# A chained maximum for attention scores, with GpSimd joining its two ends

### What does this kernel compute?

```python
q = _fq_sym(q, axis=-1)
k = _fq_sym(k, axis=-1)
v = _fq_sym(v, axis=2)
attn = jnp.einsum('bhqd,bhkd->bhqk', q, k)
attn = jax.nn.softmax(attn.astype(jnp.float32), axis=-1)
attn = _fq_unsigned(attn, axis=-1)      # scale is the row's maximum / 255
out = jnp.einsum('bhqk,bhkd->bhqd', attn, v)
```

### What does the change do?

The copy of piece c (c from 2 on) starts its running maximum from the result of piece c - 2, read from SBUF as a second scalar operand, and waits for that result. The last two of the seven results then hold the maximum of the head between them. GpSimd takes the larger of the two, times the negated scale `nsq`, and adds the constant in a second instruction. VectorE's reduction of each head is gone; only the last head keeps one, over two values. One small instruction on VectorE makes `nsq` early in the kernel.

```diff
             def make_bias(u):
 
                 j = u % 2
-                pool.wait_ge(max_ready, u + 1)
-                pool.tensor_scalar(bias[:, j:j + 1], nmax[:, j:j + 1], sq[:, u:u + 1], LN255, ALU.mult, ALU.add).then_inc(bias_ready, 1)
+                pool.wait_ge(copied, NSC * (u + 1))
+                pool.tensor_scalar(top2[:, j:j + 1], smax[:, j, NSC - 2:NSC - 1], smax[:, j, NSC - 1:NSC], nsq[:, u:u + 1],
+                                   ALU.max, ALU.mult).then_inc(top_ready, 1)
+                pool.wait_ge(top_ready, u + 1)
+                pool.tensor_scalar(bias[:, j:j + 1], top2[:, j:j + 1], 1.0, LN255, ALU.mult, ALU.add).then_inc(bias_ready, 1)
...
                     q.then(nc.vector.tensor_scalar(sq[:, :], qmax, 0.25 / 127.0, QMIN, ALU.mult, ALU.max))
+                    q.then(nc.vector.tensor_scalar(nsq[:, :], sq[:, :], -1.0, None, ALU.mult))
...
                 for c, (a, w) in enumerate(SCS):
                     dve.wait_ge(scored, NSC * u + c + 1)
-                    nc.vector.tensor_scalar(s[:, j, a:a + w], ps[:, piece_buffer(u, c), 0:w], 1.0, None,
+                    before = None
+                    if c >= 2:
+                        before = smax[:, j, c - 2:c - 1]
+                        dve.wait_ge(copied, NSC * u + c - 1)
+                    nc.vector.tensor_scalar(s[:, j, a:a + w], ps[:, piece_buffer(u, c), 0:w], 1.0, before,
                                             ALU.mult, ALU.max, accum_out=smax[:, j, c:c + 1]).then_inc(copied, 1)
-                dve.wait_ge(copied, NSC * (u + 1))
-                nc.vector.tensor_reduce(nmax[:, j:j + 1], smax[:, j, :], AX.X, ALU.max, negate=True).then_inc(max_ready, 1)
-            dve.wait_ge(max_ready, H)
+            dve.wait_ge(copied, NSC * H)
+            nc.vector.tensor_reduce(nmax[:, 1:2], smax[:, 1, NSC - 2:NSC], AX.X, ALU.max, negate=True).then_inc(max_ready, 1)
+            dve.wait_ge(max_ready, 1)
             nc.vector.tensor_scalar(bias[:, 1:2], nmax[:, 1:2], sq[:, H - 1:H], LN255, ALU.mult, ALU.add).then_inc(bias_ready, 1)
```

More of the change, by code:

```diff
@@ L136, in program @@
             ("stats2", [P, 6], F32), ("mv2", [P, 2], F32), ("ln2", [P, 4], F32),
-            ("smax", [P, 2, NSC], F32), ("nmax", [P, 2], F32), ("bias", [P, 2], F32),
+            ("smax", [P, 2, NSC], F32), ("top2", [P, 2], F32), ("nsq", [P, H], F32), ("nmax", [P, 2], F32), ("bias", [P, 2], F32),
             ("sums", [P, H], F32), ("rsum", [P, H], F32), ("last_sums", [P, WG], F32),
@@ L199, in program @@
                               "last_sums"))
+        top2, nsq = kept["top2"], kept["nsq"]
         w_shared, wd_shared = ffn["w_shared"], ffn["wd_shared"]
@@ L259, in program @@
         near_in = [sem("near_in0"), sem("near_in1")]
-        scored, copied, max_ready, bias_ready, exped = (
-            sem(n) for n in ("scored", "copied", "max_ready", "bias_ready", "exped"))
+        scored, copied, max_ready, top_ready, bias_ready, exped = (
+            sem(n) for n in ("scored", "copied", "max_ready", "top_ready", "bias_ready", "exped"))
         packed, packed_taken, unpacked, weighed = (sem(n) for n in ("packed", "packed_taken", "unpacked", "weighed"))
```

### Where does the old version spend its time?

The page is one execution under the profiler, slowest core; times in us unless marked ns, Lnnn a source line. Parts: engine busy times, 40 slices in busy tenths (PEclk is TensorE's granted clock), DMA queues, the critical chain, the costliest instruction groups (busy, mean ns, idle before and its releaser), DMA issues.

```text
span 298.3 us, 6420 instructions; the slowest of 8 cores (295.5 to 298.3 us)
## 1 busy us (share of the span) xinstructions
PE 269.4 (90%) x2581; PEld 207.0 (69%) x2581; DVE 255.5 (86%) x425; ACT 211.8 (71%) x203; POOL 210.8 (71%) x167
## 2 busy tenths in 40 slices
PE   6798799999999999887788888888888899999996
PEld 6676688888888886543555555555555698888885
DVE  5589768999999889999999999999999997686631
ACT  4633314444544458899999999999999898866641
POOL 8479346777767758889988888888888994442221
PEclk9979699999999999999999999999999999999999
DMA  5899737444367434969859694455510008997000
GB/s 157 214 271 327 163 79 184 110 100 108 63 163 133 118 69 89 140 96 146 196 140 218 159 218 85 82 88 87 90 16 0 2 19 231 315 348 283 1 1 18
DMA packets 22476, 39.73 MB, mean 133 GB/s; under 512 B 4205, under 2 KB 16958, under 8 KB 21822
## 3 DMA queue, kind: packets, MB, share of 16 engines
q1 hardware_dynamic: 14336, 32.02, 46.2%
q10 hardware_dynamic: 8110, 7.29, 10.3%
HBM read 29.17 MB, written 8.32 MB: 126 GB/s over the span
## 4 chain that ended last, share of the span: by engine, by line
PE 46%; DVE 39%; ACT 5%; POOL 3%; DMA 2%; issue 2%; SPq 1%; DVEq 0%; ACTq 0%
DVE s L1174 31%; PE pt L790 5%; PE pacc L1029 5%; PE pk L86 4%; PE pk L87 4%; PE pk L88 4%; ACT e L643 4%; PE pv L86 3%; PE pv L87 3%; PE pv L88 3%; PE pgu L86 3%; PE pgu L88 2%; PE pgu L87 2%; DMA vT<-in_ctx 2%; PE pk L749 2%; POOL pT L522 2%
## 5 line engine op out<-in xcount | busy, mean ns | idle before, releaser
L1174 DVE TENSOR_SCALAR_CACHE_REDUCE s<-ps 128x1024 f32<-128x1024 f32 (+2 forms) x112 | 116.8, 1106 | 1.4 <-PE ps L868 1.3
L522 POOL TENSOR_SCALAR pT<-words 128x2048 bf16<-128x2048 uint8 (+1 forms) x56 | 87.3, 1577 | 7.9 <-ACT words L650 6.3
L643 ACT ACTIVATE e<-s,bias,sq 128x6404 uint8<-128x6404 f32 x15 | 86.0, 5731 | 1.1
L868 PE MATMUL ps<-kT,qT 128*128 128x512 bf16 (+2 forms) x208 | 61.9, 374 | 11.4 <-DVE s L1174 7.3
L464 POOL TENSOR_TENSOR kr<-kq 128x1024 f32<-128x1024 f32 (+1 forms) x13 | 25.1, 1933 | 29.7 <-DVE kq L1104 29.6
L565 ACT ACTIVATE vT<-pv,bv 128x512 f32<-128x512 f32 (+1 forms) x25 | 15.7, 676 | 40.8 <-PE pv L88 40.8
L86 PE MATMUL pk<-wkv_hi,ctx_hi 128*128 128x256 f32 x94 | 32.2, 343 | 3.7 <-POOL ctx_lo L454 2.1
L868 PEld LDWEIGHTS ps<-kT,qT 128*128 128x128 bf16 x208 | 13.6, 97 | 29.1 <-DVE s L1174 25.8
L913 PEld LDWEIGHTS po<-v,pT 128*128 128x128 bf16 (+1 forms) x832 | 26.3, 96 | 9.6 <-POOL pT L522 6.5
L549 POOL TENSOR_TENSOR act_in<-gu,share 128x256 f32<-128x256 f32 (+1 forms) x17 | 11.6, 680 | 25.6 <-PE pat L1019 20.8
L913 PE MATMUL po<-v,pT 128*128 128x16 bf16 (+1 forms) x832 | 27.9, 170 | 1.6 <-POOL pT L522 0.9
(11 more groups left out here) (203 smaller groups left out, 635.0 us busy)
## 6 DMA issues: line engine op xcount, KB each, us to landing
w<-in_experts SPq DMA_DIRECT2D x16, 768.0 KB, 12.0
kT<-kT_parts SPq DMA_DIRECT2D x13, 600.4 KB, 7.0
vT<-in_ctx SPq DMA_DIRECT2D x11, 512.0 KB, 12.8
kT_parts<-turned ACTq DMA_DIRECT2D x11, 384.0 KB, 6.1
kT_parts<-turned ACTq DMA_DIRECT2D x11, 240.0 KB, 5.1
kT<-turned SPq DMA_DIRECT2D x36, 48.0 KB, 4.5
wkv<-in_Wkv SPq DMA_DIRECT2D x2, 256.0 KB, 5.7
vT<-in_ctx SPq DMA_DIRECT2D x2, 256.0 KB, 4.8
```

Source lines behind the costliest of these rows:

```text
L522: nc.gpsimd.tensor_scalar(*unpacking(u % 2, g), 1.0, 0.0, ALU.mult, ALU.add).then_inc(unpacked, 1)
L643: nc.scalar.activation(e8[:, u % 2, :], s[:, u % 2, :], ACT.Exp, bias=bias[:, u % 2:u % 2 + 1], scale=sq[:, u:u + 1], accum_out=sums[:, u: ...
L868: mm = nc.tensor.matmul(ps[:, piece_buffer(u, c), b - a:b - a + m], qT[:, u, :], kT[:, u % NEAR, b:b + m], start=True, stop=True)
L1174: nc.vector.tensor_scalar(s[:, j, a:a + w], ps[:, piece_buffer(u, c), 0:w], 1.0, None, ALU.mult, ALU.max, accum_out=smax[:, j, c:c + 1]).t ...
```

### How fast was the old version?

| what | value |
|---|---|
| time of the kernel, median of 2 runs | 298.9 us (298.67 to 299.13) |
| span of the profiled execution, slowest core | 298.3 us (cores 295.5 to 298.3) |
| PE busy | 269.4 us, 90% |
| DVE busy | 255.5 us, 86% |
| ACT busy | 211.8 us, 71% |
| POOL busy | 210.8 us, 71% |
| DVE score copies (L1174), share of the chain that ended last | 31% |

### What happened to the run time?

New time over old: 1.0194, so slower.

| | before | after |
|---|---|---|
| time, median | 299.76 us (10 runs) | 305.59 us (11 runs) |
| ratio, with its 95% interval | | 1.0194 (1.0165 to 1.0222) |
| span of the profiled execution, slowest core | 298.3 us | 306.8 us |
| spans of the eight cores | 295.5 to 298.3 us | 299.9 to 306.8 us |

The change made the kernel slower by about 5.8 us. The forecast was 299.3 us with a range up to 300.8. The two profiled spans lie further apart than that, by 8.5 us: the profiled execution of the kernel after was its longest, 308.55 us against a median of 305.59.

The account below looks back on a forecast made before the run. VectorE's score copies were taken as the bound. The 2.9 us freed by the reduction shrank to 0.7 us gained, or 0.9 us lost with the operand; weighing the operand's cost gave plus 0.4 us: 299.3 us, range 297.4 to 300.8.

Parts of the forecast that it names:

- VectorE's copies as the bound: Score stage, 147.33 us until the last head's copies end: waits stay on VectorE's copies, heads 7.46 us apart, no gap.
- up to 0.24 us per head would be freed: End of each head on VectorE: removing the reduction frees up to 0.24 us, 2.9 us over some 12 heads.
- 55 ns per copy: Five of seven copies read their start from SBUF; if 55 ns each stay visible, they cost 0.275 us per head.
- a little less than its full size: Weight on the score copies' operand cost: somewhat likelier than not, at a little under full size, plus 0.4 us.
- all five chained copies: The five of seven score copies per head reading their start from SBUF, charged together at 0.275 us per head.
- GpSimd's second instruction: Bias at a head's end: two GpSimd instructions of about 0.27 us replace one, bias some 0.14 us later.
- loop over two heads through GpSimd: Copies, bias and GpSimd's widenings: 14.79 us, 7.40 per head without operand charge; 15.07 us, 7.53 with it.
- The strongest other case: Score stage: operand free behind the running copy, GpSimd hides its second instruction, full 0.24 us per head won, 296.0 us.

### Why was the prediction wrong?

The main cause of the measured 5.8 us is the starting value that the score copies read from SBUF. Each such copy of 1024 columns took 1280 ns instead of 1220, and four of them stand on the path of every head, which puts heads 7.70 us apart instead of 7.46. Put alone into the kernel before, with the wait that goes with it, this operand made 303.63 us of 300.00. Taken out of the changed kernel, with the waits and all else left, it gave back 4.5 of the 5.8 us by the ratios (1.0043 for 1.0194): 301.20 us against 300.00, heads 7.46 us apart. The second cause, about 0.8 us, is the small instruction that makes the negated scale `nsq`.

- **What bounds the stage.** The prediction took VectorE's copies as the bound, without a gap. That was right for the copies of 1024 columns. It was wrong for the end of a head. The last of the seven pieces of a head has 512 columns, and TensorE may only fill the buffer of the next head's first piece once the piece before the last is copied. From there to the first copy of the next head 0.85 us pass, while the short copy keeps VectorE for 0.61 us up to the reading of its accumulator. TensorE's multiplication with the values, which stands ahead of that piece in its order, did not set this: it ended 0.12 us after the short copy's start in the kernel before and just at it in the kernel after, and TensorE's load for the piece came 0.20 and 0.19 us after that start.
- **What the reduction is worth.** The prediction said that up to 0.24 us per head would be freed. This is the step that failed: the reduction lay inside those 0.85 us and its removal freed nothing. With the reduction alone taken out, the gap stayed 0.85 us, VectorE stood idle there until TensorE released it, and heads stayed 7.46 us apart. The chain of waits of the kernel before had named VectorE throughout, although two arrivals, the end of the reduction and TensorE's scores, fell together; a chain names only one of them.
- **What the operand costs.** The prediction read it from two tiny instructions, 214 and 159 ns, as 55 ns per copy, and asked whether it would stay visible in a stream. It does: 60 ns, at 1024 columns as at 512 (686 to 746 ns). The size was nearly right, although the two instructions also differed in where their input lay (SBUF and PSUM); one with constants that reads SBUF took 153 ns in the kernel before, so that made little. The prediction weighed the cost at a little less than its full size and, above all, set it against a saving that wasn't there. It also charged all five chained copies; the last one lies in TensorE's shadow, so four count: 7.46 + 4 x 0.06 = 7.70 us.
- **GpSimd's second instruction.** The prediction closed a loop over two heads through GpSimd, 7.40 us per head without and 7.53 us with the operand. That loop never set the time: with both GpSimd instructions in place and the operand gone, heads were 7.46 us apart. In the changed kernel ScalarE did wait 0.3 us for a bias on average (4.6 us over 15), and it cost nothing, as the copies were the slower side.
- **What the prediction left out.** The instruction that negates the scale was given no price. It took 1.39 us instead of 0.17, since it ended only when GpSimd's running instruction of 1.89 us did (63.84 and 63.80 us), and the stage of the keys ended 0.83 us later. That was so on all eight cores, with the two ends within 0.04 us. Alone in the kernel before, it made a ratio of 1.0043 (1.0015 to 1.0071). Made from PSUM instead, while the same GpSimd instruction ran, it took 0.17 us, and the stage of the keys was 1.0 us shorter; the changed kernel then took 303.65 us, ratio 1.0155 (1.0129 to 1.0181) in place of 1.0194 (1.0165 to 1.0222), which the times alone don't tell apart. The Trainium skill, "SBUF — State Buffer", section "Who interferes with whom", has the mechanism: VectorE and GpSimd share a pair of SBUF ports, a `tensor_scalar` that runs in a two-port mode needs it, and whoever comes second is blocked until the other's instruction ends. The trace agrees in both the end times and the change of the source; which mode the instruction ran in, it does not show.
- **The strongest other case** was put on the faster side, 296.0 us, if the operand were free. GpSimd's second instruction was hidden, as that case assumed. But the operand wasn't free, and with the operand gone from the changed kernel nothing was won either: 301.20 us against 300.00.

The sum by parts, on a core of each kernel without a head interval of 8.4 us or more: 3.59 us between the first and the last head, 0.30 us behind, 0.83 us in the stage of the keys, 4.7 us of 5.8. By cause that is 3.5 us for the starting value (what taking it out gave back there), 0.83 us for `nsq`, and 0.35 us for one longer interval. About 1 us stays open. It seems to go with the starting value: without it the time fell by about 4.5 us, 1 us more than on those cores, though the intervals leave that much room. The likely cause is TensorE's clock. Cores of the changed kernel showed stretches at its lower level of 1.2 GHz in the attention (0.95 to 0.98 mean granted clock from 150 to 235 us in five of eight, 1.00 on all eight in the kernel before, where six cores had such a stretch earlier, around 140 to 150 us). Two dummy matmuls ahead of each score piece but the first, in heads 4 to 15, kept the mean at 1.00 there and went with a span 1.3 us shorter on an average core, 300.5 for 301.8 us. But the time, that of the slowest core, fell only from 305.59 to 305.09 us, which the intervals don't tell apart, so this cause is not shown. Nor is it known what makes one interval per core 0.35 us longer. In it VectorE waits at the end of a head for TensorE's first piece, 1.21 us from the start of the short copy instead of 0.85. It was there on all cores of every kernel without the reduction per head; of the kernels that kept it, it shows once on one core of the kernel before.

### What carries over to other kernels?

An instruction that seems to sit in a bound engine's stream is worth only what is left after the next arrival: before removing it, look up when the other inputs of the following instruction are ready, above all where a short piece leaves a double buffer little time. A scalar operand from SBUF cost VectorE the same 60 ns on 512 and on 1024 columns, so it is dear in a stream of many short instructions and cheap once: five operands to save one small reduction were a bad trade. A tiny `tensor_scalar` from SBUF to SBUF can be held until GpSimd's running instruction ends, 1.39 us here; the same value made from PSUM took 0.17 us.

### What did the runs show of the hardware?

- A VectorE copy with accumulator from PSUM takes 60 ns longer with its starting value in SBUF than with a constant: 1280 for 1220 ns at 1024 columns, and the copies of a stream start 1.20 to 1.21 us apart instead of 1.14 to 1.15, so nothing of it is hidden behind the running copy. At 512 columns it is 746 for 686 ns. A wait on a semaphore that is already up added nothing (1220 ns and 7.46 us per head with the waits kept).
- A VectorE `tensor_scalar` on 128x16 values took 1387 ns reading SBUF while GpSimd ran a `tensor_tensor` of 1.89 us, and 174 ns reading PSUM at the same place. The kernel before had a case of the same kind that went unnoticed: a scale of the last key piece, 128x48, made from SBUF, took 0.88 us and ended at 111.20 us, where GpSimd's instruction ended at 111.15 us, while the ones made from PSUM took 0.22 us on 128x64. Reading SBUF is not slow by itself: made from SBUF on 128x64 while GpSimd ran nothing, the same scale took 0.20 us. A row of the timeline of GpSimd in the kernel before:

```profile
109.26 1.89 POOL L467 TENSOR_TENSOR klo<-kr 128x1024 bf16<-128x1024 f32 x1
```

And rows of the timeline of VectorE in the kernel before:

```profile
50.84 0.20 DVE L1095 TENSOR_SCALAR kscale<-amax 128x64 f32<-128x64 f32 x1
...
103.87 0.22 DVE L1095 TENSOR_SCALAR kscale<-pq 128x64 f32<-128x64 f32 x1
...
110.32 0.88 DVE L1095 TENSOR_SCALAR kscale<-amax 128x48 f32<-128x48 f32 x1
```
